# A hybrid Mamba, expert and attention kernel: Mamba stage with turned tap rows, float32 B and C, loads and store by halves

### What does this kernel compute?

```python
xz = hidden_states @ in_proj_w.T
x, z = jnp.split(xz, 2, axis=-1)
x = silu(causal depthwise convolution of x, 4 taps, plus conv_b)
dt = jax.nn.softplus(x @ dt_w.T + dt_b)
Bm = (x @ B_w.T).reshape(B_, L, NHEADS, D_STATE)
Cm = (x @ C_w.T).reshape(B_, L, NHEADS, D_STATE)
A = -jnp.exp(A_log)
def step(h, inp):
    x_t, dt_t, B_t, C_t = inp
    A_bar = jnp.exp(A[None, :] * dt_t)[..., None, None]
    h = A_bar * h + dt_t[..., None, None] * B_t[:, :, None, :] * x_t[..., None]
    y_t = jnp.einsum('bhpn,bhn->bhp', h, C_t) + D[None, :, None] * x_t
    return (h, y_t)
y = _layernorm(y, ln_w, ln_b)
y = y * jax.nn.silu(z)
output = y @ out_proj_w.T
```

### What was edited?

The tap rows, once a load of their own (`taps_w`), are turned on TensorE from the convolution weights; X and the front weights are loaded by halves of the partitions on two queues. The step sizes get a small product of their own and a VectorE addition of the bias; x rows are transposes. B and C are float32 products of unsplit operands. The eight zero products of the start are now three after X's first statistics, three after the transposes, two after the tap rows. Scans, y, layer norm, gate and output projection go by tiles. Four experts' weights instead of seven are rounded early, one more at the end of the stage, four instead of one inside the first expert layer. The result is stored by tiles on two queues.

```diff
-        EARLY = 7
+        EARLY = 4
...
-            sp.dma_start(X[:, :, :], x).then_inc(s_x, 16)
-            sp.dma_start(taps_s[:, :, :].rearrange("p t n -> p (t n)"),
-                         taps_w).then_inc(s_tap_row, 16)
-            sp.dma_start(mamba_s[:, :], mamba_w).then_inc(s_mw, 16)
+            sp.dma_start(X[0:P // 2, :, :], x[0:P // 2]).then_inc(s_x, 16)
+            sp.dma_start(front_s[0:P // 2, :], front_w[0:P // 2]).then_inc(s_front, 16)
             for dst, src in ((latent_s, latent_w), (low_s, low_w), (w_o_s, w_o_t)):
                 sp.dma_start(dst[:, :], src).then_inc(s_aw, 16)
+            sp.dma_start(mamba_s[:, :], mamba_w).then_inc(s_mw, 16)
             for k in range(1 + NE):
                 sp.dma_start(raw[:, k, :, :], moe_w[k]).then_inc(s_raw[k], 16)
...
-            sp.wait_ge(m_res[1], C)
-            sp.dma_start(out[:, :, :], X[:, :, :]).then_inc(s_out, 16)
-            sp.wait_ge(s_out, 16)
+            sp.wait_ge(m_res[1], 1)
+            sp.dma_start(out[:, 0, :], X[:, 0, :]).then_inc(s_out, 16)
+            sp.wait_ge(s_out, 16 * C)
...
-                    pool.tensor_copy(turn_dt[:, k, P * (1 - k):P * (1 - k) + NH], dt_w_s[:, k, :]).then_inc(s_turn_dt, 1)
-                pool.wait_ge(s_bc_parts, 1)
-                pool.tensor_tensor(bc_lo, bc_s, bc_hi.bitcast(F32), ALU.subtract).then_inc(s_bc_parts, 1)
-
-            def output_weights():
...
-                act.dma_start(front_s[:, :], front_w).then_inc(s_front, 16)
+                act.dma_start(X[P // 2:P, :, :], x[P // 2:P]).then_inc(s_x, 16)
+                act.dma_start(front_s[P // 2:P, :], front_w[P // 2:P]).then_inc(s_front, 16)
...
-                act.copy(av[:, :], PS[0:HD, 7, 4 * HD:5 * HD]).then_inc(s_small, 1)
+                act.wait_ge(s_la, 1)
+                act.activation(AB[:, :, :], la[:, :, :], ACT.Exp, scale=-1.0).then_inc(s_ab, 1)
+
...
                 for k in range(KI):
+                    round_high(0, k)
                     act.wait_ge(s_c_ps, k + 1)
                     act.copy(c_t[:, k, :], PS[:, (1, 7)[k], 0:T]).then_inc(s_ct, 1)
...
-                for k in range(EARLY):
+
+                for k in range(1, EARLY):
                     for part in range(2):
                         round_high(k, part)
...
+                turned_gate(0)
+                act.wait_ge(s_gt_ps, 1)
+                act.copy(g_t[:, 0, :], PS[:, 2, 0:DI]).then_inc(s_gt, 1)
+                turned_gate(1)
+                act.wait_ge(s_ymv, C)
+                act.activation(ylg[:, :], ymv[:, :, 1], ACT.Ln, bias=LN_EPS).then_inc(s_ylg, 1)
+                act.wait_ge(s_ylg, 1)
...
+                act.copy(small[:, 2 * HD:3 * HD], PS[0:HD, 7, 5 * HD:6 * HD]).then_inc(s_small2, 1)
                 for part in range(2):
                     round_high(EARLY, part)
...
-                    if m == 0 and n in (3, 4):
-                        round_high(NE, n - 3)
+                    if m == 0 and n in range(3, 3 + 2 * (NE - EARLY)):
+                        round_high(EARLY + 1 + (n - 3) // 2, (n - 3) % 2)
...
+            act.wait_ge(m_res[1], C)
+            act.dma_start(out[:, 1, :], X[:, 1, :]).then_inc(s_out, 16)
...
-                pe.wait_ge(s_zero, 1)
-                keep_clock(8, 7)
+                pe.wait_ge(s_mv, 1)
+                keep_clock(3, 7)
                 pe.wait_ge(s_ident, 1)
                 for c in range(C):
                     pe.wait_ge(s_xn, c + 1)
                     pe.transpose(PS[:, c, 0:P], xn[:, c, :], eye).then_inc(s_xn_ps, 1)
-                keep_clock(1, 7)
-                pe.wait_ge(s_front, 16)
+                keep_clock(3, 7)
+                pe.wait_ge(s_front, 2 * 16)
+                for t in range(TAPS):
+                    mm = pe.transpose(tap_rows[:, t, :], conv_w_s[:, 0, t:t + 1].broadcast_to((P, P)), eye)
+                mm.then_inc(s_tap_row, 1)
+                keep_clock(2, 7)
                 pe.wait_ge(s_xnt_a, 1)
                 pe.wait_ge(s_xnt_d, 1)
                 pe.matmul(PS[:, 3, 0:T], w_in_s[:, P:2 * P], xn_t[:, TAPS - 1:], start=True, stop=True).then_inc(s_xc_ps, 1)
 
-                pe.wait_ge(s_w_tap, 1)
                 pe.wait_ge(s_zero, 4)
                 for t in range(TAPS):
+                    pe.wait_ge(s_w_tap, t // (TAPS // 2) + 1)
                     mm = pe.matmul(PS[:, 2, 0:T], w_tap[:, t, :], xn_t[:, t:t + T], start=t == 0, stop=t == TAPS - 1)
...
-                        mm = pe.matmul(x_rows[:, c, k * P:(k + 1) * P + NH], xs_t[:, k, rows(c)], turn_dt[:, k, :],
-                                       start=False, stop=k == KI - 1)
-                mm.then_inc(s_xr_ps, 1)
-
-                def project(bank, weights, n, place):
-
-                    o = PS[:, bank, place * T:(place + 1) * T]
+                        mm = pe.transpose(x_rows[:, c, k * P:(k + 1) * P], xs_t[:, k, rows(c)], eye)
+                    return mm
...
+                attention_products()
+                pe.wait_ge(s_mw, 16)
+                pe.wait_ge(s_xs, 2)
+                for c in range(C):
                     for k in range(KI):
-                        pe.wait_ge(s_xs_parts, 2 * (k + 1))
-                        first = (weights * KI + k) * DI + n * P
...
-                    return mm
-
-                pe.wait_ge(s_bc_parts, 2)
-                project(0, 0, 0, 0)
-                project(0, 0, 1, 1).then_inc(s_b_ps, 1)
-                project(1, 1, 0, 0).then_inc(s_c_ps, 1)
+                        mm = pe.matmul(v_raw[:, c, :], xs_t[:, k, rows(c)], dt_w_s[:, k, :], start=c == 0 and k == 0,
+                                       stop=c == C - 1 and k == KI - 1)
+                mm.then_inc(s_v_ps, 1)
+                rows_of_x(0)
+                rows_of_x(1).then_inc(s_xr_ps, 1)
+
+                def project(bank, weights, n, place, k):
+
+                    first = (weights * KI + k) * DI + n * P
+                    return pe.matmul(PS[:, bank, place * T:(place + 1) * T], bc_s[:, first:first + P], xs_t[:, k, :],
+                                     start=k == 0 and place == 0, stop=k == KI - 1 and (place == 1 or bank > 0))
+
+                def turned_decays(half):
+                    for h in (2 * half, 2 * half + 1):
+                        for c in range(C):
+                            at_ = (h % 2) * T + c * P
+                            mm = pe.transpose(PS[:, 2 + half, at_:at_ + P], AB[:, c, h:h + 1].broadcast_to((P, P)), eye)
+                    mm.then_inc(s_ab_ps, 1)
+
+                project(0, 0, 0, 0, 0)
+                project(0, 0, 0, 0, 1)
+                project(0, 0, 1, 1, 0)
+                project(0, 0, 1, 1, 1).then_inc(s_b_ps, 1)
+                pe.wait_ge(s_ab, 1)
+                turned_decays(0)
+                project(1, 1, 0, 0, 0)
+                project(1, 1, 0, 0, 1).then_inc(s_c_ps, 1)
+                pe.wait_ge(s_xdt, 1)
+                turned_decays(1)
                 pe.wait_ge(s_small, 3)
-                project(7, 1, 1, 0).then_inc(s_c_ps, 1)
...
-                pe.wait_ge(s_ct, KI)
                 for c in range(C):
...
-                pe.wait_ge(s_xdt, C * KI)
-                for h in range(NH):
+
+                def y_first(h):
                     pe.wait_ge(s_mix, h + 1)
-                    last = h == NH - 1
                     own = slice(h * HP, (h + 1) * HP)
-                    m0 = pe.matmul(PS[:, 0, own], mix[:, h, 0:P], xdt[:, 0, own], start=False, stop=last)
-                    if last:
-                        m0.then_inc(s_y_ps, 1)
+                    return pe.matmul(PS[:, 0, own], mix[:, h, 0:P], xdt[:, 0, own], start=False, stop=h == NH - 1)
+
+                def y_second(h):
+                    own = slice(h * HP, (h + 1) * HP)
                     pe.matmul(PS[:, 1, own], mix[:, h, P:T], xdt[:, 0, own], start=False, stop=False)
-                    m1 = pe.matmul(PS[:, 1, own], mix[:, h, T:DEC], xdt[:, 1, own], start=False, stop=last)
-                m1.then_inc(s_y_ps, 1)
-
-                for c in range(C):
+                    return pe.matmul(PS[:, 1, own], mix[:, h, T:DEC], xdt[:, 1, own], start=False, stop=h == NH - 1)
+
+                y_first(0)
+                y_second(0)
+                y_first(1)
+                y_second(1)
+                y_first(2)
+                y_first(3).then_inc(s_y_ps, 1)
+                y_second(2)
+                y_second(3).then_inc(s_y_ps, 1)
+
...
-                pe.matmul(PS[0:HD, 7, 0:HD], av[:, :], w_o_s[:, :], start=True, stop=True).then_inc(s_aw_ps, 1)
-                keep_clock(2, 3)
-                pe.wait_ge(s_wo, KI)
-                norm_biases(0)
-                for c in range(C):
+                def turned_rows(c):
...
+                turned_gate(0)
+                turned_rows(0)
+                turned_gate(1)
+                pe.wait_ge(s_wo, KI)
+                norm_biases(0)
```

(159 more changed lines are left out.)

31 lines of the change are left out of this document (5 added, 26 removed).

### What does the profiler show before the change?

The page is one execution under the profiler, slowest core; times in us unless marked ns, Lnnn a source line. Parts: engine busy times, 40 slices in busy tenths (PEclk is TensorE's granted clock), DMA queues, the critical chain, the costliest instruction groups (busy, mean ns, idle before and its releaser), DMA issues.

```text
span 119.3 us, 2394 instructions; the slowest of 8 cores (118.1 to 119.3 us)
## 1 busy us (share of the span) xinstructions
PE 110.0 (92%) x840; PEld 92.5 (78%) x840; DVE 83.9 (70%) x237; ACT 81.5 (68%) x184; POOL 45.7 (38%) x63
## 2 busy tenths in 40 slices
PE   5679999989899999999999787999989999999991
PEld 2148698878499999999945465886639999999991
DVE  4259865975838768977863899971583895788771
ACT  4160859979778997777734787678367897777720
POOL 6219975999999999300000014444000000000000
PEclk9985999999999999999999999999999999999999
DMA  2999999500000017000000000000000004700001
GB/s 40 229 304 327 319 300 323 206 0 3 0 0 5 3 55 300 0 5 0 0 0 0 0 3 5 0 0 5 0 0 0 0 3 74 280 6 0 5 0 44
DMA packets 2908, 8.48 MB, mean 71 GB/s; under 512 B 560, under 2 KB 848, under 8 KB 2896
## 3 DMA queue, kind: packets, MB, share of 16 engines
q1 hardware_dynamic: 2752, 8.06, 21.4%
q10 hardware_dynamic: 144, 0.27, 1.0%
HBM read 8.18 MB, written 0.15 MB: 70 GB/s over the span
## 4 chain that ended last, share of the span: by engine, by line
PE 74%; DVE 13%; ACT 4%; DMA 4%; issue 3%; DVEq 0%; ACTq 0%
PE PS L816 8%; PE PS L850 7%; PE PS L821 7%; PE PS L852 7%; PE PS L817 7%; PE PS L851 7%; DMA X<-x 4%; PE PS L655 3%; PE PS L673 3%; PE PS L1012 3%; PE PS L984 2%; DVE dec L1145 1%; DVE k_z L1372 1%; DVE dec L1146 1%; DVE neg_max L1392 1%
## 5 line engine op out<-in xcount | busy, mean ns | idle before, releaser
L1237 DVE TENSOR_TENSOR h_lo<-PS,h_hi 128x512 fp32r<-128x512 f32 x34 | 23.2, 688 | 8.1 <-ACT PS L532 7.8
L531 ACT ACTIVATE h_hi<-PS 128x512 fp32r<-128x512 f32 (+1 forms) x38 | 21.9, 577 | 7.5 <-PE PS L821 7.5
L330 POOL TENSOR_TENSOR w_lo<-raw,w_hi 128x512 fp32r<-128x512 f32 x18 | 22.4, 1284 | 2.3 <-ACT w_hi L457 2.3
L816 PE MATMUL PS<-XH,w_hi 128*128 128x256 f32 x72 | 20.5, 286 | 0.8 <-DVE XH L1229 0.8
L850 PE MATMUL PS<-h_hi,w_hi 128*128 128x256 f32 x72 | 20.4, 284 | 0.0
L821 PE MATMUL PS<-XL,w_hi 128*128 128x256 f32 x72 | 20.4, 283 | 0.0
L532 ACT ACTIVATE PS<-PS 128x512 f32<-128x512 f32 x34 | 20.3, 598 | 0.0
L852 PE MATMUL PS<-h_lo,w_hi 128*128 128x256 f32 x72 | 20.2, 281 | 0.0
L851 PE MATMUL PS<-h_hi,w_lo 128*128 128x256 f32 x72 | 20.2, 281 | 0.0
L817 PE MATMUL PS<-XH,w_lo 128*128 128x256 f32 x72 | 20.1, 281 | 0.0
L655 PE MATMUL PS<-still 128*128 128x512 bf16 x53 | 14.4, 417 | 1.3 <-DVE still L1173 1.3
(11 more groups left out here) (233 smaller groups left out, 220.9 us busy)
## 6 DMA issues: line engine op xcount, KB each, us to landing
raw<-moe_w SPq DMA_DIRECT2D x9, 512.0 KB, 12.0
gates_b<-gates_d SPq DMA_DIRECT2D x2, 768.0 KB, 6.7
mamba_s<-mamba_w SPq DMA_DIRECT2D x1, 662.0 KB, 7.2
gates_b<-gates_d SPq DMA_DIRECT2D x2, 256.0 KB, 4.3
front_s<-front_w ACTq DMA_DIRECT2D x1, 262.0 KB, 4.4
taps_s<-taps_w SPq DMA_DIRECT2D x1, 256.0 KB, 5.4
X<-x SPq DMA_DIRECT2D x1, 128.0 KB, 4.2
out<-X SPq DMA_DIRECT2D x1, 128.0 KB, 1.7
```

The costliest lines, as they stand in the source:

```text
L330: pool.tensor_tensor(w_lo[:, k, part, :], raw[:, k, part, :], w_hi[:, k, part, :].bitcast(F32), ALU.subtract).then_inc(s_w_lo, 1)
L531: act.activation(h_hi[:, n % RING, cols], PS[:, n % RING, cols], ACT.Silu)
L816: pe.matmul(o, hi, XH[:, :], start=True, stop=False)
L1237: dve.tensor_tensor(h_lo[:, n % RING, cols], whole(n, cols), h_hi[:, n % RING, cols].bitcast(F32), ALU.subtract).then_inc(m_lo[m], 1)
```

### How fast was the old version?

| what | us |
|---|---|
| time, median of 3 runs | 121.89 (121.57 to 123.0) |
| the profiled execution: its own time | 120.96 |
| its span on the slowest core (all: 118.1 to 119.3) | 119.3 |
| TensorE busy | 110.0 (92%) |
| VectorE, ScalarE, GpSimd busy | 83.9, 81.5, 45.7 |
| Mamba stage: X landed | 5.04 |
| zero products ahead of it (8) | 1.26 to 4.80 |
| gate products done, first scan starts | 12.62, 19.64 |
| first product of the expert layer | 32.55 |

### Did it help?

New time over old: 1.0711, so slower.

The changed kernel took 130.82 us (median of 4 executions, 130.54 to 131.33), the kernel before 122.12 us (121.57 to 123.0). The ratio is 1.0711, with a 95% interval of 1.0619 to 1.0803: slower by 7%. The profiled execution took 130.54 us, its slowest core spanned 128.8 us.

The account below looks back on a forecast made before the run. TensorE's queue with hand-overs to VectorE and ScalarE was to set the pace for 32 us, then the expert layer keeps TensorE full; 121.9 - 2.4 - 0.2 - 0.5 + 0.4 = 119.2 us, range 117.6 to 121.2.

Parts of the forecast that it names:

- the first scan: Way to the first scan: float32 B and C and step sizes taken first start it near 17.2 us, gain 2.4 us.
- the start: Kernel's opening: X lands maybe 1 us earlier, but zero products and tap transposes precede the convolution at half clock; net gain 0.2 us.
- the tail with the store: Tail by tiles, one zero product less and the result stored by halves: gain 0.5 us.
- the roundings: First expert layer: six more weight roundings use up ScalarE's slack and stop TensorE for about 0.4 us.
- The prediction's rival: Zero products delay the convolution 2.5 us at half clock, roundings cost TensorE 3 us: about 124.3 us; chance of slower 0.07.
- ScalarE's table: Way to the first scan: the table's readiness sets the start, with AB ready near 16.8 us, 2.2 us after it.

### Why was the prediction wrong?

Forecast were 119.2 us and a range of 117.6 to 121.2; measured were 130.82 us where the kernel before took 122.12, 7% slower.

The main cause of the measured outcome is the granted TensorE clock: in the changed kernel it falls from 1.00 to 0.81 at 12.4 to 14.1 us on all eight cores of the profiled execution, and stays there to the end. From the first expert product to the last addition to X the slowest core took 93.5 us instead of 84.0, and from the first scan to the first expert product 15.47 instead of 12.91, of which 0.7 us is the new code (below). That the clock and not the new code costs this is seen where it did not fall: two cores of an execution of the changed kernel kept 1.00 and spanned 117.1 and 117.5 us, six fell and spanned 127.1 to 129.1.

The step that failed is the sum's silent one: it moved the time of before by four terms (the first scan, the start, the tail with the store, the roundings) and took the clock of 1.00 in all the rest as given, a term put at nothing without a reason. In its place the runs showed a clock of 0.81 and a loss of 9.4 us behind the Mamba stage. The prediction's rival was of the wrong kind, too: it feared half clock in the opening and the cost of the roundings, 124.3 us; a clock lowered by an opening that runs faster was not on the list.

What brings the fall about. The change makes the opening dense: X lands 1.46 us earlier, the tap load is gone (VectorE waited for it on two of eight cores before, 0.50 and 0.72 us), and the zero products run nearly up to the convolution. So the convolution's eight passes take 1.89 to 2.11 us on all eight cores, in place of 1.99 to 3.54 in the kernel before, where at least one core of each pair (0 and 1, 2 and 3, and so on) ran part of them at half rate. Call it a fall of a pair when its clock goes to 0.81. Over all profiled executions with real data, both cores of a pair took 2.2 us or less in 11 pairs, and 10 of them fell; at least one took 2.3 us or longer in 17, and one fell. The line between the two groups was drawn with the results at hand. The runs, with the pairs that fell:

| kernel | us | pairs that fell |
|---|---|---|
| changed | 130.82 | 15 of 16 |
| changed, with the zero products of before | 128.7 | 15 of 16 |
| before, with the new zero products only | 132.75 | 12 of 16 |
| changed, no zero products in the opening | 119.07 in one, else 129.16 to 130.9 | 6 of 24 |
| before, loads by halves only | 123.76 | 0 of 8 |
| before, float32 B and C only | 122.23 in one, else 131.23, 132.73 | 2 of 12 |
| before | about 122, with a fallen pair 131.51 to 134.44 | 6 of 56 |

So the new zero products alone are enough, and the rest of the change without them is enough too; which part of that rest does it (earlier X, no tap load) was not tried by itself. Float32 B and C alone and the loads by halves alone are not enough: their counts cannot be told from those of before. Most falls come before B begins. In the changed kernel with a cleared tile in place of the convolution's and z's moving data, none of the four pairs of the profiled execution fell at 12 to 14 us, though all their convolutions ran in 2.15 us or less; so the fall at that moment takes these products with real data at full rate, and not their place in the queue alone. In three further executions of that kernel 5 of 12 pairs had a mean clock of 0.866 to 0.868, an estimated fall at 37 us, so the clock can be lost later too. z by itself is not enough: in 10 of the 17 pairs with a slower convolution, z's four passes took 1.02 to 1.03 us, full rate, on both cores, and one of the 10 fell. It stays a matter of odds: a pair fell with convolutions of 2.42 and 3.00 us, and one with 2.00 and 2.00 did not. The convolution without z was not tried, nor what one core of a pair alone would do, and why two neighbours fall together stays open.

The Trainium skill, in "TensorE: Matmul & The Clock Gate", Part 1, describes a peak-current limiter that takes the clock to 13/16 while dense products run, and that operands of zeros do not set off. The 0.81 of the rows and the profiled execution with a cleared tile, 1.00 on all cores, agree. The page puts it down to the whole die once a third core is busy; here the pairs of one die part: in the kernel before with the new zero products cores 0 and 1 had 0.831 and cores 2 and 3 0.986 and 1.000, and in the profiled execution before the change all eight cores ran the dense expert layers at 1.00.

The other points, at full clock by core 1 of the changed kernel without zero products in the opening, the slowest of the six that kept 1.00 in its profiled execution (117.5 us):

- The way to the first scan was forecast 2.4 us shorter, the opening 0.2. In the changed kernel the gate products ended at 12.52 instead of 12.62 us (0.1) and the scan started at 17.25 instead of 19.64 (2.4 in all); at full clock 17.35. Right to 0.2 us, in part by luck: ScalarE's table, which was to set the start, was ready at 14.46 us, but the step sizes reached ScalarE at 14.75, and AB (the decays that TensorE turns for the scan) was ready at 16.39 instead of 16.8. Its turning then stood behind B's eight products on TensorE, which took 2.10 us at the lower clock, to 16.69, where 1.72 were forecast.
- X was to land 1 us earlier and landed 1.46 us earlier; zero products and tap transposes gave it back, as said: the convolution started 1.4 us later and ran in 1.97 us instead of 3.47, a gain that the forecast, at half clock, did not count.
- The tail was to gain 0.5 us. From the first scan to the first expert product it took 13.6 us at full clock, 12.9 before: 0.7 lost. Three scans now stand ahead of the first weighing, and from the first scan to the last weighing VectorE takes 5.93 us instead of 5.52, 0.4 of the 0.7; the rest is not traced.
- Six more roundings in the expert layer were to cost 0.4 us. They cost nothing that can be seen: from the first expert product to the last addition 84.0 us at full clock, as before.

In sum the work of the change is worth 1.8 us of span at full clock (117.5 against 119.3) where 2.7 us were forecast, and the fall of the clock costs about 11 (128.8 against 117.5).

### What carries over to other kernels?

A full TensorE at a granted clock of 1.00 is a condition of the sum and not a constant: ask of a change that makes all cores start dense products sooner and together whether the clock will still be there behind it. Read the clock by cores and over several executions; when one pair of cores is 10 us longer than another with the same program, the median of the slowest core hides what the code itself is worth. Gains of 2 us in the opening are small against 10 us behind it, so a denser warm-up is timed on all cores before anything is built on it.

### What did the runs show of the hardware?

- The clock fell by pairs of cores, at about the same time on both (12.6 and 12.8, 13.9 and 14.1 us in the changed kernel; 0.2 us apart in each of the 11 profiled pairs that fell), and in no profiled execution did it rise again before the end.
- At 0.81 the expert products follow each other every 0.133 us and not every 0.119: a ratio of 1.12, less than 1/0.81 = 1.23. From the first expert product to the last addition the kernel lost 11% and not 23%; why is not shown.
- A column of 1.00 ahead of the first change of the clock is not full rate: in the changed kernel three zero products take 1.46 us from 4.17 us on at a shown 1.00, where six take 1.75 us at 30.14 us and a shown 0.81. In an opening durations are to be read, not the column.
